# A second accumulator for the odd tiles of the message sums, token norms on ScalarE, features first in the first stage, last messages sent during the softmax

## The edit

Six edits. In the sums, the odd tiles (g = 1, 3) of a group are added to `odd`, the even ones to `acc`, so that an add waits for the one two tiles back; the four one-hot matrices of a group are made by one `tensor_tensor` in place of four `tensor_scalar`. GpSimd adds `odd` into `acc` and clears it at the start of way 1's softmax, VectorE adds it at the end of way 1's sums. The last two groups' messages are sent in way 0's softmax, whose scratch rows move from `xn` to `res`. In the first stage the features are loaded and normed ahead of the work on the edges, with 9 chunks compared ahead of the loop in place of 20. The tokens are normed by ScalarE in place of GpSimd. The type numbers of four tiles are loaded at once on TensorE in the typed linear stage.

```diff
@@ first stage
-            EARLY = 6
-            BEFORE = 20
-            FROM = 8
+            BEFORE = 9
+            FROM = 0
@@ its loads (SyncE): x, in two parts, moved ahead of the edges
+                sp.dma_start(xn[:, 0:d.FULL, :], x[0:d.FULL * P, :].rearrange("(b p) c -> p b c", p=P)).then_inc(x_in, 16)
                 load_edges(ends[0][:], dst.rearrange("(n o) -> n o", o=1), e_in)
                 load_edges(ends[1][:], src.rearrange("(n o) -> n o", o=1), e_in)
-                sp.dma_start(xn[:, 0:d.FULL, :], x[0:d.FULL * P, :].rearrange("(b p) c -> p b c", p=P)).then_inc(x_in, 16)
@@ its VectorE: placing the types and the norm moved ahead of the edges' numbers
+                groups.place(dve, link, ps_n, ones, lane, tile_type)
...
+                layer_norm_stats(dve, var_ready, std_ready, link, xn, 1)
+                normalize(dve, xn, xn, xn_ready)
                 dve.wait_ge(e_in, 96)
...
-                for c in range(EARLY):
-                    compare(At(0, c))
...
-                        for c in range(EARLY, BEFORE):
+                        for c in range(BEFORE):
                             compare(At(0, c))
@@ gather stage, GpSimd
                 walk(pool, NG, step)
-                send(At(0, NG - 2))
-                send(At(0, NG - 1))
-                for s in range(4):
-                    pool.wait_ge(msg_out[s], 16 * G * len(range(s, NG, 4)))
@@ soften
-                flat = xn[:].rearrange("p b c -> p (b c)")
+                flat = res[:].rearrange("p b c -> p (b c)")
...
                         if way == 0:
+                            for t in (NG - 2, NG - 1):
+                                send_messages(pool, At(0, t))
+                            for s in range(4):
+                                pool.wait_ge(msg_out[s], 16 * G * len(range(s, NG, 4)))
                             pool.wait_ge(keys_set, 1)
                             pool.memset(acc[:], 0.0).then_inc(acc_clear, 1)
+                            pool.memset(odd[:], 0.0).then_inc(acc_clear, 1)
+                            pool.wait_ge(acc_clear, 2)
+                        else:
+                            pool.tensor_tensor(acc[:, 0:NB, :], acc[:, 0:NB, :], odd[:], ALU.add).then_inc(acc_clear, 1)
                             pool.wait_ge(acc_clear, 1)
+                            pool.memset(odd[:], 0.0).then_inc(acc_clear, 1)
+                            pool.wait_ge(acc_clear, 2)
@@ add_up, VectorE
-                            dve.tensor_scalar(key_hot[:, a.slot(2), g, :], lane[:, 0:P], rel[:, way, ds(a.t * G + g, 1)], None,
+                            dve.tensor_tensor(key_hot[:, a.slot(2)], lane[:, 0:P].unsqueeze(1).broadcast_to([P, G, P]),
+                                              rel[:, way, ds(a.t * G, G)].unsqueeze(2).broadcast_to([P, G, P]),
                                               ALU.is_equal).then_inc(hot_ready, 1)
...
-                            if a.c or g:
-                                dve.wait_ge(key_added, a.t * G + g)
-                            node = acc[:, ds(at[g], 1), :].rearrange("p o c -> p (o c)")
+                            if a.c or g >= 2:
+                                dve.wait_ge(key_added, a.t * G + g - 1)
+                            node = (odd[:, ds(at[g] + (-NB) if way else at[g], 1), :] if g % 2 else acc[:, ds(at[g], 1), :]).rearrange("p o c -> p (o c)")
                             dve.tensor_tensor(node, node, ps_key[:, g, 0:d.MSG], ALU.add).then_inc(key_added, 1)
...
                         dve.wait_ge(key_added, NG * G)
+                        if way:
+                            dve.tensor_tensor(acc[:, NB:KB, :], acc[:, NB:KB, :], odd[:], ALU.add).then_inc(halves_added, 1)
+                            dve.wait_ge(halves_added, 1)
@@ typed linear, TensorE: four type numbers in one load
-                    ty = pe.value_load(tile_type_i[0:1, ds(a.t, 1)], min_val=0, max_val=T - 1)
+                    ty = four[a.c % 4]
@@ expert routing
-                    for b in range(NB):
-                        pool.tensor_scalar(xn[:, b, :], xn[:, b, :], mean[:, b:b + 1], rstd[:, b:b + 1], ALU.subtract,
-                                           ALU.mult).then_inc(normed, 1)
...
+                    for b in range(NB):
+                        act.activation(xn[:, b, :], xn[:, b, :], ACT.Identity, bias=mean[:, b:b + 1],
+                                       scale=rstd[:, b:b + 1]).then_inc(normed, 1)
```

More of the change, by code:

```diff
@@ L210, in gnn_ffn_kernel @@
         type_i = sbuf(top, "type_i", [P, NB], I32)
+        slot_st = sbuf(top, "slot_st", [P, 4, d.G], I32)
         logits = sbuf(top, "logits", [P, NB, d.X])
@@ L367, in load_edges @@
                                  a[d.EFULL * EC:E, :].rearrange("(p c) a -> p (c a)", p=1)).then_inc(landed, 16)
+                sp.dma_start(xn[:, 0:d.FULL, :], x[0:d.FULL * P, :].rearrange("(b p) c -> p b c", p=P)).then_inc(x_in, 16)
+                sp.dma_start(xn[0:d.TAIL, d.FULL, :], x[d.FULL * P:N, :]).then_inc(x_in, 16)
                 load_edges(ends[0][:], dst.rearrange("(n o) -> n o", o=1), e_in)
                 load_edges(ends[1][:], src.rearrange("(n o) -> n o", o=1), e_in)
-                sp.dma_start(xn[:, 0:d.FULL, :], x[0:d.FULL * P, :].rearrange("(b p) c -> p b c", p=P)).then_inc(x_in, 16)
-                sp.dma_start(xn[0:d.TAIL, d.FULL, :], x[d.FULL * P:N, :]).then_inc(x_in, 16)
                 sp.dma_start(typed_x_dram.rearrange("(t p) c -> p t c", p=P), zeros[:].unsqueeze(1).broadcast_to([P, TT, D])).then_inc(filled, 16)
@@ L460, in _ @@
                 dve.wait_ge(half_ready, 1)
[L461 to L471, removed]
                 def compare(a):
@@ L487, in _ @@
                                   lane[:, 0:T].unsqueeze(1).broadcast_to([P, NB, T]), ALU.is_equal).then_inc(is_ready, 1)
-                for c in range(EARLY):
-                    compare(At(0, c))
-                dve.wait_ge(x_in, 32)
-                layer_norm_stats(dve, var_ready, std_ready, link, xn, 1)
                 dve.wait_ge(counted, 1)
@@ L497, in _ @@
                 link(dve.tensor_copy(type_row[:], row_f[:]))
+                dve.wait_ge(x_in, 32)
+                layer_norm_stats(dve, var_ready, std_ready, link, xn, 1)
                 normalize(dve, xn, xn, xn_ready)
+                dve.wait_ge(e_in, 96)
+                for way in range(2):
+                    link(dve.tensor_scalar(lo_i[:], ends[way][:], P - 1, None, ALU.bitwise_and))
+                    link(dve.tensor_scalar(hi_i[:], ends[way][:], 7, None, ALU.arith_shift_right))
+                    if way == 0:
+                        link(dve.tensor_copy(erec[:, 0:EC, 4], lo_i[:]))
+                    link(dve.tensor_copy(lo_f[:, :, way, :], lo_i[:].rearrange("p (n j) -> p n j", j=C)))
+                    dve.tensor_copy(hi_f[:, :, way, :], hi_i[:].rearrange("p (n j) -> p n j", j=C)).then_inc(lanes_ready, 1)
+                    dve.wait_ge(lanes_ready, way + 1)
+                dve.tensor_copy(erec[:, 0:EC, 0], ends[1][:])
+                link(dve.tensor_copy(erec[:, 0:EC, 5], ends[0][:]))
                 def fold_q(wt, wst):
@@ L521, in choose @@
                         compare(c)
-                walk(dve, TT, choose, 1, FROM)
+                walk(dve, TT, choose)
                 flat = lambda t: t[:].rearrange("p w b -> p (w b)")
@@ L576, in _ @@
                 act.dma_start(bq_st[:], bq).then_inc(wq_in, 16)
+                act.wait_ge(var_ready, 1)
+                act.activation(rstd[:], tmp_b[:], ACT.Sqrt).then_inc(std_ready, 1)
                 for n in range(NTC):
@@ L579, in _ @@
                     act.copy(rows_sb[:, n, :], ps_row[0:TC, n % 2, 0:P]).then_inc(row_copied, 1)
-                act.wait_ge(var_ready, 1)
-                act.activation(rstd[:], tmp_b[:], ACT.Sqrt).then_inc(std_ready, 1)
                 act.wait_ge(q_folded, 1)
@@ L615, in _ @@
                 pe.transpose(ps_t[:, 0, 0:NB], type_f[:], ident[0:NB, 0:NB]).then_inc(type_turned, 1)
+                pe.wait_ge(is_ready, 1)
+                pe.matmul(ps_n[:, 0, 0:NB * T], before[:], is_type[:].rearrange("p b t -> p (b t)"), start=True, stop=True)
+                pe.matmul(ps_n[:, 1, 0:NB * T], ones[:], is_type[:].rearrange("p b t -> p (b t)"), start=True, stop=True).then_inc(counted, 1)
                 pe.wait_ge(lanes_ready, 2)
@@ L621, in _ @@
                     pe.transpose(ps_row[0:TC, n % 2, 0:P], lo_flat[:, n * TC:(n + 1) * TC], ident[:]).then_inc(row_tp, 1)
-                pe.wait_ge(is_ready, 1)
-                pe.matmul(ps_n[:, 0, 0:NB * T], before[:], is_type[:].rearrange("p b t -> p (b t)"), start=True, stop=True)
-                pe.matmul(ps_n[:, 1, 0:NB * T], ones[:], is_type[:].rearrange("p b t -> p (b t)"), start=True, stop=True).then_inc(counted, 1)
                 pe.wait_ge(half_ready, 1)
@@ L670, in _ @@
                 turn_node(At(0, 0))
-                walk(pe, TT, step, 1, FROM)
+                walk(pe, TT, step)
```

(64 more changed lines are left out.)

## The program it belongs to

```python
# graph layer: typed K, Q, V per node; per edge a score and a value row, both ways
att, v     = edge_msgs(K[row], Q[col], V[row], e1, e2)
att_i, v_i = edge_msgs(K[col], Q[row], V[col], e2, e1)
att   = seg_softmax(att, col, n)          # softmax over the edges of one end node
att_i = seg_softmax(att_i, row, n)
res   = concat([(v * att[:, :, None]).reshape(-1, H * DK), e0], axis=1)
res_i = concat([(v_i * att_i[:, :, None]).reshape(-1, H * DK), e0], axis=1)
agg = segment_sum(res, col, n) + segment_sum(res_i, row, n)
o   = typed_linear(concat([agg, agg], axis=1), Wa, ba, node_type)
x   = x + (layernorm(o + layernorm(x)) * gamma[node_type] + beta[node_type])
# experts
xt = layernorm(x)
probs = softmax(xt @ Wr + br); top_p, top_idx = top_k(probs, 2)
xn = (xt - mu) * rsqrt(var + 1e-5)
y  = per expert: gelu((xn * ln_g + ln_b) @ W1 + b1) @ W2 + b2
x  = x + weighted sum of the two chosen y
```

## Where the time went without the edit

| | |
|---|---|
| median of 3 runs | 3674.73 us (3667.91 to 3677.22) |
| the profiled execution | 3668.17 us, span 3665.4 us |
| TensorE busy | 2608.0 us (71%) |
| VectorE busy | 2205.1 us (60%) |
| ScalarE busy | 1272.7 us (35%) |
| GpSimd busy | 1829.8 us (50%) |
| mean granted TensorE clock | 0.742 of full |
| stages, by the timeline | first stage 0 to about 285 us; gather stage ends at 2041; softmax of way 0 from 2041 to 2119, its sums to 2454; softmax and sums of way 1 from 2454 to about 2845; expert routing from 3143, expert loop from 3199 |

### One profiled run, no edit

How to read it: one execution, slowest core, us unless ns; L and a number is a source line. 1 busy time by engine, 2 the same in 40 slices (tenths; PEclk the granted TensorE clock), 3 DMA queues, 4 the chain that set the end, 5 groups by cost and what they waited for, 6 DMA issues and landing times. The chain is left out here.

```text
span 3665.4 us, 62929 instructions
## 1 busy us (share of the span) xinstructions
PE 2608.0 (71%) x12452; PEld 1514.3 (41%) x12453; DVE 2205.1 (60%) x5166; ACT 1272.7 (35%) x4787; POOL 1829.8 (50%) x1867
## 2 busy tenths in 40 slices
PE   3993666662777777777776588886888455399995
PEld 2542444441222222222222443344333134299994
DVE  8664666661655555555555689987899826611113
ACT  0222333331333333333333166653666211033331
POOL 3006777775777777777777223321222452522221
PEclk6995555555776666666666599996999776599997
DMA  8237111112667776776767067742555773455555
GB/s 274 92 100 248 55 55 55 55 44 68 214 217 220 217 218 217 217 219 218 218 218 210 29 166 182 178 124 70 163 163 165 234 240 95 165 179 180 185 175 179
DMA packets 448504, 597.49 MB, mean 163 GB/s; under 512 B 105890, under 2 KB 382630, under 8 KB 447927
## 3 DMA queue, kind: packets, MB, share of 16 engines
q1 hardware_dynamic: 361570, 374.65, 34.3%
q0 software_dynamic: 76432, 212.70, 18.4%
q10 hardware_dynamic: 10436, 9.39, 0.8%
HBM read 422.25 MB, written 174.23 MB: 163 GB/s over the span
## 5 line engine op out<-in xcount | busy, mean ns | idle before, releaser
L1201 PE MATMUL ps_dst<-wide,node_hot 128*128 x880 | 680.9, 945 | 38.6 <-ACT xn L1141 37.0
L1473 PE MATMUL ps_key<-xn,key_hot 128*128 128x260 f32 x1760 | 580.6, 432 | 112.6 <-DVE acc L1449 90.8
L1012 POOL DMA_INDIRECT messages_to_src<-xn,slot_st x440 | 429.7, 977 | 148.1 <-issue 133.2
L1002 POOL DMA_INDIRECT kv<-node_rows,row_st x440 | 427.4, 971 | 145.3 <-issue 124.3
L752 POOL DMA_INDIRECT edge_records<-rec_st,place x416 | 404.7, 973 | 126.8 <-issue 126.8
L1201 PEld LDWEIGHTS ps_dst<-wide,node_hot 128*128 128x128 f32 x880 | 264.1, 316 | 461.7 <-issue 461.7
L1473 PEld LDWEIGHTS ps_key<-xn,key_hot 128*128 128x128 f32 x1760 | 266.3, 189 | 426.5 <-DVE acc L1449 278.8
L1449 DVE TENSOR_TENSOR acc<-acc,ps_key 128x260 f32 x880 | 371.5, 422 | 21.3 <-PE ps_key L1473 12.5
L1441 DVE TENSOR_SCALAR key_hot<-lane,rel 128x128 f32<-128x128 f32 x880 | 325.1, 370 | 54.8 <-PE ps_key L1473 40.3
L1417 POOL TENSOR_TENSOR xn<-xn,att_src 128x448 f32<-128x448 f32 x110 | 103.6, 942 | 321.1 <-DMA xn<-messages_to_src 321.1
L1417 POOL TENSOR_TENSOR xn<-xn,scores 128x448 f32<-128x448 f32 x110 | 103.4, 940 | 289.9 <-DMA xn<-messages_to_dst 289.9
(11 more groups left out here) (391 smaller groups left out, 5021.3 us busy)
## 6 DMA issues: line engine op xcount, KB each, us to landing
w<-in_L_ffn_W SPq DMA_DIRECT2D x57, 1024.0 KB, 5.4
messages_to_dst<-kv SPq DMA_DIRECT2D x110, 512.0 KB, 3.0
xn<-messages_to_dst SPq DMA_DIRECT2D x110, 512.0 KB, 3.8
xn<-messages_to_src SPq DMA_DIRECT2D x110, 512.0 KB, 3.6
lo_row<-lo_rows SPq DMA_DIRECT2D x52, 512.0 KB, 3.7
rel_row<-rel_rows SPq DMA_DIRECT2D x110, 128.0 KB, 4.8
kvq_by_type<-qkv SPq DMA_DIRECT2D x43, 252.0 KB, 2.0
w<-in_L_ffn_W SPq DMA_DIRECT2D x1, 8192.0 KB, 28.6
```

Of the source, the lines that this page charges most:

```text
L1002: pool.indirect_dma_start(kv[:, s, g, 0:ROW], None, kvq_dram[:, :], bass.IndirectOffsetOnAxis(ap=row_st[:, s, g:g + 1], axis=0)).then_inc( ...
L1012: pool.indirect_dma_start(to_src_dram[:, :], bass.IndirectOffsetOnAxis(ap=slot_st[:, s, g:g + 1], axis=0), msg[:, s, g, :], None).then_inc ...
L1201: last = pe.matmul(ps_dst[:, g, 0:ROW], node_hot[:, h, g, :], tab[:, ds(at[g], 1), :].rearrange("p o c -> p (o c)"), start=True, stop=True)
L1473: pe.matmul(ps_key[:, g, 0:d.MSG], key_hot[:, a.slot(2), g, :], ring[:, a.slot(4), g, :], start=True, stop=True).then_inc(summed, 1)
```

## Expected

The prediction took VectorE to bound the sums, the largest term (264 of 290 us busy). Its terms, 3675 - 108 + 30 - 20 - 6 - 12, gave 3559 us; it said 3562 us, range 3510 to 3625.

## Timing with the edit

Faster: a run takes 5.7% less time than it did.

The changed kernel takes 3460.94 us (median of 4 runs, 3459.97 to 3466.63) against 3673.2 us before (4 runs): a ratio of 0.943, 95% interval 0.9408 to 0.9451, that is 212 us less. The prediction was 3562 us, range 3510 to 3625: the direction held, the size did not. The profiled execution took 3460.09 us, its span 3458.3 us, 207.1 us shorter than before.

What follows compares the result with a forecast made beforehand.

Steps and rivals of the forecast that it cites:

- The placements that the prediction priced at over 1.1 us of a group: Sums, VectorE: four placements a group cost over 1.1 us; one comparison of 512 columns, about 0.6 us, replaces them.
- With waits among the three I take 2.55 us: 220 x 0.49 = 108 us saved: Sums: VectorE needs 2.3 us a group, ScalarE and DMA close behind; with waits 2.55 instead of 3.04, saving 108 us.
- Of that some comes back: Both softmaxes and VectorE's last add: GpSimd's added memsets and 6500-column add, plus that last add, cost 30 us in all.
- the 5 us laid to the second clearing in way 0's softmax: Way 0's softmax: a memset half as long joins the accumulator's memset that held a VectorE copy, costing 5 us.
- The first stage: Norm starts some 20 us earlier, loop 30 us earlier, with 11 more chunks at 1 us extra: 20 us saved.
- The messages sent in the softmax: Last messages sent in way 0's softmax instead of the gather stage: 6 us saved.
- The tokens' norm on ScalarE: Routing: GpSimd's 42.8 us norm holds it; on ScalarE about 10 us beside VectorE's chain, saving 12 us.
- The type numbers: Typed linear stage: loading the type numbers of four tiles at once saves 0 us.
- The way to the other side: Sums paced by loads and weighing stay 3.04 us a group; GpSimd costs 60, other edits give 38: 3697 us; slower 0.03.

## Review

### Why the prediction was wrong

The prediction summed its terms to 3559 us and said 3562; the kernel took 3460.94 us. By stages it forecast 116 us less and 207 us of span were gone. Of the 91 us between them, 83 lie in the loops that sum the messages.

**Main cause of the gain, mechanism right.** 191 of the 207 us come from these loops. VectorE set their pace, and each add into the accumulator waited for the add before it: 0.42 us, and 0.21 us more until the next could start, 0.63 us a tile. The placement of a tile's one-hot matrix fitted into that gap. With two accumulators adds start 0.34 us apart, and one comparison a group does the placing. It takes both edits: with the second accumulator and placements tile by tile a group of four tiles takes 2.65 and 2.71 us in the two ways, with one accumulator and the merged comparison 2.98 and 3.02, with neither 3.02 and 3.18, with both 2.29 and 2.17. In the loops that is 93 us saved by the second accumulator alone, 23 us by the merged comparison alone, 191 us by both. The placements that the prediction priced at over 1.1 us of a group were thus worth 0.1 us while the chain stood. Whole kernels: 3558.25 and 3632.96 us with one edit, beside 3682.45 us for the kernel before in the same runs, and 3460.94 us with both, beside 3673.2 us.

**The step that failed: "With waits among the three I take 2.55 us: 220 x 0.49 = 108 us saved".** Both ends of the difference were mis-sized.

- After: the group was put at VectorE's own need, 2.3 us, and 0.25 us of waits because ScalarE and the DMA stood close behind. The measured group is 2.23 us in the mean of both ways, and VectorE is busy 97 to 98% of it. Its own work, estimated from the steps of its adds and the length of its comparison, is about 2.2 us in way 0 and 2.1 in way 1, so the waits come to 0.05 to 0.1 us, not 0.25, and the rest of the miss is that way 1's comparison is held less by GpSimd (0.79 us on average, 0.95 in way 0). ScalarE needs 2.0 us a group and ran beside it, and in way 0 the DMA share rose from 0.71 to 0.90, 179 to 234 GB/s. With GpSimd's multiply halved, tile 1 left unweighed, the loop went to 2.12 us with VectorE still busy 96 to 98%, so 2.23 was not the loads' pace. 0.32 us too much on 220 groups is 70 us.
- Before: the 3.04 us of way 0 was taken for way 1 too. Way 1 took 3.18 us, its placements 0.39 us on average where way 0's took 0.35; its last add ended at 2888.8 us, where the table of stages before has "about 2845". Some 15 us were thus left out.

**"Of that some comes back": 30 us forecast, 32.5 us measured, one part for another reason.** Way 1's softmax grew by 19.0 us, as GpSimd's add of 6500 columns (13.86 us) and clearing (6.33 us) held two VectorE copies for 14.54 and 5.81 us; with both left out it took 84.9 us, its old length. VectorE's last add took 6.93 us, as forecast (7). But the 5 us laid to the second clearing in way 0's softmax came from elsewhere: that stretch grew by 6.5 us, and with the last messages sent in the gather stage again (and the other parts outside the loops undone too) it fell back to 80.8 us with the clearing still in it. Sent in the softmax, they put the clearing off by 12 us. By the timelines VectorE has then gone through seven of its twenty pieces at ScalarE's pace, 1.45 us each, before it is held; held at the start, it finds all later pieces waiting and makes up for part of the hold at 0.84 us a piece. That this is the whole of the 6.2 us is read from the two timelines and was not tried apart.

**The first stage: 20 us forecast, 10.2 us measured** by the time at which the edge counts are ready (265.5 and 255.3 us); the stretch up to the gather's last lookup lost 12.5 us. The loop over the typed tiles started 26 us earlier (from 108.9 to 82.6 us), not 30, and ran 15 us longer (170.6 us in place of 155.4) with its 11 more chunks, not 11. Its first two steps took 7.28 and 4.21 us where the next took 3.77, which is the 4 us between. The first ran at a granted clock of 0.50, the 1.2 GHz level (the stretch from 81 to 89 us), after a stretch in which TensorE had only the counts' matmuls, 1.9 us in every 2.7: its projecting matmuls took 3.30 us there and 1.64 us two steps on, at 1.00.

**The messages sent in the softmax: 6 us forecast, 11.8 us measured** at the barrier, of which 6.2 us come back in the softmax. **The tokens' norm on ScalarE: 12 us forecast, 15.6 us measured**; ScalarE took 12.39 us for it where GpSimd took 42.81 us, and with GpSimd's norm put back the routing took 55.1 us again in place of 40.3. **The type numbers: 0 forecast, 9.0 us measured** in the stage, of which the load per tile put back accounts for 5 us; the rest is open.

**The way to the other side**, loops paced by the landing of loads, needed the group to stay at 3.04 us and would have given 3697 us. It did not stay: the queues moved 31% more per microsecond (179 to 234 GB/s) once VectorE went faster, although a load then took 5.0 us to land in way 0 where it had taken 3.8.

### What to carry to other kernels

Where an engine is 90% busy with a chain of dependent instructions in its stream, price the start-to-start step of each instruction, independent and dependent, and not its duration: here the same add costs 0.34 us of the engine independent and 0.64 us in a chain. Work that fits in the chain's gaps is nearly free as long as the chain stands, so cutting that work and cutting the chain are worth less apart (23 and 93 us here) than together (191 us). A resource that is 70% busy behind a slower one was here no reason to add a large wait to the estimate, since its share was set by the slower one; and each copy of a loop needs its own row before it is multiplied.

### What the runs showed of the hardware

- A VectorE add of 260 columns with one input in PSUM shows 0.42 us but lets the next start after 0.34 us; behind a semaphore from the add before it the step is 0.64 us. The Trainium skill's page "VectorE: DVE Perf Modes", section "The DRAIN you can't avoid", reports eight copies that took as long with a semaphore after each as with one only after the last. Here every add signals a semaphore, and waiting for that of the add just before, in place of the one two back, costs 0.30 us an instruction (0.64 and 0.34 us); for these adds the measurement decides.
- A GpSimd memset or add stops a VectorE copy for its whole length (10.06 us for a copy of two columns, 14.54 us for one that takes 1.08 us alone). A comparison with two SBUF inputs is held by a GpSimd multiply as well (1.24 us in place of 0.68).
- One `tensor_tensor` of 512 columns (0.68 us, 0.60 us to the next start) replaces four `tensor_scalar` of 128 columns that took 0.20 us each of VectorE's time when nothing held them.
- GpSimd normed a block of 256 columns in 1.71 us (42.81 us for 25) while VectorE was working on tiles in SBUF; ScalarE took 0.50 us (12.39 us for 25).
- The queues moved 254 GB/s in the sums with GpSimd's work halved, against 179 GB/s before: the rate seen before was the kernel's, not the chip's.
